# Local attention: norms and rotations a step behind the projections, products first on VectorE

## Chip, cores and metric

One core of a Trainium2 chip runs the whole program, a chain of eight transformer stages on 4096 tokens of 128 numbers. The metric is the device time of one launch in microseconds (us). The change concerns one stage, the two layers of local attention.

## The reference, cut to what matters

Each of two layers does, for 8 heads of 64 and windows of 64 tokens (each window sees itself and the one before it):

```python
h = shift_token(x)                       # half of the features come from the token before
q, k, v = split(h @ wqkv)                # 3 x 512 columns, as 8 heads of 64
q = l2norm(q) * qs;  k = l2norm(k) * ksc
q, k = rotary_xpos(q, k)                 # x*cos*scale + rotate_half(x)*sin*scale (k: /scale)
sim = einsum('bhwid,bhwjd->bhwij', 8 * bq, look_around(bk))
attn = softmax(where(mask, -max, sim))
x = x + einsum('bhwij,bhwjd->bhwid', attn, look_around(bv)) @ wo
```

## The kernel before, in words

`local_attention` (line 2041) is called once for each layer by `l1_ffn` (line 2031), between other phases; it runs alone, from a first barrier to a last one. The tokens are 32 tiles of 128 (`N = NT`), four to a sequence (`TPS`). Everything is float32 but the mask band. It is a software pipeline written out by hand: each engine has its own list, a loop over steps `at`, and in a step works on tiles of different age. Engines meet only by semaphores. In step `at` of the kernel before:

- TensorE (lines 2133 to 2220): projects q and k of tile `at` (line 2143, `h` times `w`); scores of tile `at-2` (band at line 2152, then 32 small products at 2159); projects v and vo (v a window earlier) of tile `at`; turns p of tile `at-3`, two halves (2170); turns q and k of tile `at-1` (2179); every fourth step the output product of a sequence (2199), eight passes; weighs v of tile `at-3` by p (2190).
- ScalarE (2222 to 2285): squares q and k of tile `at` (2228), takes o of tile `at-4` (2267), copies v (2234), four exponentials of tile `at-2` (2245), copies vo (2234), four more exponentials, copies q and k turned of tile `at-1` (2255, 2258).
- VectorE (2287 to 2349): sums of squares of q and k of tile `at` (2294, `total`); the row maxima of the scores of tile `at-2` (2311) and from them and `rn` the bias of the exponentials (2314); the products of q and k of tile `at` with the rotation tables, cos and sin in one instruction (2304); the two copies of turned p of tile `at-3` (2325); the reciprocal of the sums of the exponentials of tile `at-2` (2319); every fourth step the addition of the output (2331).
- GpSimd (2351 to 2404): scales p of tile `at-3` (2391); `rnorm`, the clamp (2365) and the power -1/2 (2367) of the sums of tile `at`; `rotate`, for q and for k two additions of 128x256 that bring product halves together (2379), and for k a factor (2384); every fourth step shift copies for a sequence two ahead (2358, 2359).

One step's normal order around the ring: projection, square, then VectorE's list. The program has 37 steps for 32 tiles (`N + 5`).

The results of projections, turns and output go through five PSUM banks. A list `order` (lines 2108 to 2114) numbers all these tasks in the order in which TensorE issues them, and task i uses bank i mod 5: it may be written when the task five before it has been emptied (`fill_wait`, line 2117). With eight tasks in a step, the second half of p waits for the q product's bank, turned q for the k product's, turned k for v, the next q for vo, the next k and v for the two halves of p; the output product, a ninth task, waits for vo of the same step. Buffers: `prod` holds one tile of products, so the products of a tile wait until the rotation of the tile before has read them (`prod_taken`, line 2302); `v` is a ring of four tiles, turned q of three, `ss` and `rn` of four, `turnable` of two.

Lines 2309 to 2314, in which the bias waits for the maxima and for `rn`:

```python
                dve.wait_ge(s_ready, n + 1)
                at_least(dve, exped, 2 * (n - 1))
                dve.tensor_reduce(nm[:, n % 2], ps_s[:], AX.X, ALU.max, negate=True)
                dve.drain()
                dve.wait_ge(rn_ready, n + 1)
                dve.tensor_tensor(bias[:, n % 2], nm[:, n % 2], rn[:, n % 4, 0:H].rearrange("p (i e) -> p e i", e=2), ALU.mult).then_inc(biased, 1)
```

Of the kernel before, what the change touches and what calls it, by code (L numbers as in the profile page):

```python
# [13 lines left out]
P = 128  # L14
NSEQ = 8
SEQ = 512
TPS = SEQ // P
# [2023 lines left out]
def local_attention(nc, yT, c, t, layer):  # L2041
# [3 lines left out]
    INNER = H * D  # L2045
    PAD = WINDOW
    N = NT
    BANKS, VRING, QRING = 5, 4, 3
    with ExitStack() as ctx:
        ph = Phase(nc, ctx, f"l1l{layer}")  # L2050
        w = ph.sb("w", [P, 3 * INNER])
# [7 lines left out]
        sq = ph.sb("sq", [P, 2, INNER])  # L2059
        ss, rn = ph.sb("ss", [P, 4, 2 * H]), ph.sb("rn", [P, 4, 2 * H])  # L2060
        turnable = ph.sb("turnable", [P, 2, 2, INNER])
        prod = ph.sb("prod", [P, 2, 2, INNER])
        qT = ph.sb("qT", [P, QRING, PAIRS, P])
        kT = ph.sb("kT", [P, 2, PAIRS, PAD + SEQ])
        v = ph.sb("v", [P, VRING, 2, INNER])
# [40 lines left out]
        clear(nc, ph.sems)  # L2106

        order = []
        for at in range(N + 5):
            order += [(kind, at - late) for kind, late in (("q", 0), ("k", 0), ("v", 0), ("vo", 0), ("pe0", 3), ("pe1", 3), ("qT", 1), ("kT", 1))  # L2110
                      if 0 <= at - late < N]
            if at >= 4 and (at - 4) % TPS == TPS - 1:
                order.append(("y", (at - 4) // TPS))
        where = {task: (i % BANKS, i // BANKS) for i, task in enumerate(order)}
        live = lambda n: 0 <= n < N

# [17 lines left out]
        def _(pe):  # L2134
# [64 lines left out]
                    mm = pe.matmul(ps, wo[:, i, :], oT[:, b % 2, i, :], start=(i == 0), stop=(i == PAIRS - 1))  # L2199
                mm.then_inc(full(task), 1)  # L2200

            for at in range(N + 5):
                if live(at):
                    project("q", at)
                    project("k", at)
                if live(at - 2):
                    scores(at - 2)
                if live(at):
                    project("v", at)
                    project("vo", at)  # L2210
                if live(at - 3):
                    turn_p(at - 3, 0)
                    turn_p(at - 3, 1)
                if live(at - 1):
                    turn("qT", at - 1)
                    turn("kT", at - 1)
                if at >= 4 and (at - 4) % TPS == TPS - 1:
                    output((at - 4) // TPS)
                if live(at - 3):
                    weigh(at - 3)  # L2220

        @block.scalar
        def _(act):
# [42 lines left out]
                    act.wait_ge(filled[bank], nth + 1)  # L2266
                act.copy(oT[:, b % 2, :, qt * P:(qt + 1) * P], ps_o[:]).then_inc(o_taken, 1)

            for at in range(N + 5):
                if live(at):  # L2270
                    square("q", at)
                    square("k", at)
                if live(at - 4):
                    take_o(at - 4)
                if live(at):
                    take_v("v", at)
                if live(at - 2):
                    exps(at - 2, 0)
                if live(at):
                    take_v("vo", at)  # L2280
                if live(at - 2):
                    exps(at - 2, 1)
                if live(at - 1):
                    take_turned("qT", at - 1)
                    take_turned("kT", at - 1)

        @block.vector
        def _(dve):
            def total(kind, n):
                which = 0 if kind == "q" else 1  # L2290
                dve.wait_ge(squared, 2 * n + which + 1)
                if which == 0:
                    at_least(dve, rn_ready, n - 3)
                dve.tensor_reduce(ss[:, n % 4, which * H:(which + 1) * H], sq[:, which, :].rearrange("p (h d) -> p h d", d=D), AX.X,  # L2294
                                  ALU.add).then_inc(summed, 1)
                if which == 1:
                    dve.drain().then_inc(ss_ready, 1)

            def products(kind, n):
                which, qt = (0 if kind == "q" else 1), n % TPS  # L2300
                task = (kind, n)
                at_least(dve, prod_taken, 2 * (n - 1) + which + 1)
                ps = take_wait(dve, task).rearrange("p (h d) -> p h d", d=D)
                dve.tensor_tensor(prod[:, which].rearrange("p a (h d) -> p a h d", d=D), ps.unsqueeze(1).to_broadcast([P, 2, H, D]),  # L2304
                                  tables[:, qt, which].unsqueeze(2).to_broadcast([P, 2, H, D]), ALU.mult).then_inc(prod_ready, 1)
                dve.drain().then_inc(free(task), 1)

            def maxima(n):
# [25 lines left out]
            for at in range(N + 5):  # L2334
                if live(at):
                    total("q", at)
                    total("k", at)
                if live(at - 2):
                    maxima(at - 2)
                if live(at):  # L2340
                    products("q", at)
                    products("k", at)
                if live(at - 3):
                    take_p(at - 3, 0)
                    take_p(at - 3, 1)
                if live(at - 2):
                    inverse(at - 2)
                if at >= 4 and (at - 4) % TPS == TPS - 1:
                    add_y((at - 4) // TPS)

        @block.gpsimd
        def _(pool):
# [17 lines left out]
            def rotate(kind, n):  # L2370
# [6 lines left out]
                out, straight, crossed = view(turnable[:, n % 2, which, :]), view(prod[:, which, 0, :]), view(prod[:, which, 1, :])  # L2377
# [15 lines left out]

            shifted(0)
            shifted(1)
            for at in range(N + 5):
                if live(at - 3):
# [238 lines left out]
```

## Time and profile before

| what | value |
|---|---|
| median of 3 runs | 3734.8 us (3731.42 to 3751.38) |
| the profiled execution | 3729.7 us, its span 3727.9 us |
| local attention, layer 0, stretch 1244.6 to 1630.0 | 385.4 us |
| local attention, layer 1, stretch 1764.0 to 2151.4 | 387.4 us |
| TensorE, VectorE, ScalarE, GpSimd busy in the span | 77%, 55%, 49%, 31% |

The profile is one execution. Times are us from the start of the span unless marked ns. PE is TensorE's products, PEld its weight loads, DVE VectorE, ACT ScalarE, POOL GpSimd, SP the engine that issues DMAs; L2314 is line 2314 of the kernel. A row of the timeline may merge equal neighbours (x4). In brackets stands how long the engine was idle before, and what released it; a name with a q (DVEq) is an engine's sequencer, as after a drain, and "issue" is idle time in which the profile shows nothing that was waited for. In steps of four the stage repeats itself, so one step and one output step show it.

### The profile page before, as it was taken

How to read it: one execution, taken by the hardware profiler on the slowest of the kernel's cores; microseconds unless marked ns; L12 is line 12 of the kernel's file. 1: busy time of each engine (PE TensorE's matmuls, PEld its weight loads, DVE VectorE, ACT ScalarE, POOL GpSimd, SP SyncE). 2: the span in 40 equal slices, each digit the busy share in tenths (PEclk: the TensorE clock that was granted, in tenths of full speed). 3: DMA queues.
4: the chain of work that ended last, by engine and by line, in shares of the span. 5: the costliest groups of instructions: out<-in, count | busy, mean ns of one | idle time of the engine just before them, and what ended most of it. 6: DMA issues, size and time to landing. Idle time of an engine off the chain costs nothing. (4 is left out here: it accounts for less than half of the span.)

```text
span 3727.9 us, 48528 instructions
## 1 busy us (share of the span) xinstructions
PE 2864.9 (77%) x15668; PEld 1356.7 (36%) x15668; DVE 2064.9 (55%) x3806; ACT 1811.3 (49%) x3830; POOL 1140.0 (31%) x1089
## 2 busy tenths in 40 slices
PE   6888866548888688867888766649997698886787
PEld 3588711212222344432444422434443122222433
DVE  3664367346773566633666523545555488863577
ACT  5617455415555566652666643322223067776222
POOL 0150323033432588810888600150000423300000
PEclk8988968757888899978999988869999589998799
DMA  1051000022220000000000000000000222200000
GB/s 37 23 85 13 3 0 0 5 55 53 53 54 2 20 1 1 2 7 19 1 1 1 1 7 5 1 27 1 0 0 10 51 53 53 48 7 1 22 0 23
DMA packets 87307, 69.65 MB, mean 19 GB/s; under 512 B 42936, under 2 KB 80592, under 8 KB 86832
## 3 DMA queue, kind: packets, MB, share of 16 engines
q1 hardware_dynamic: 87088, 66.93, 8.6%
q8 instruction: 113, 1.85, 0.2%
q14 instruction: 106, 0.87, 0.1%
HBM read 47.51 MB, written 19.40 MB: 18 GB/s over the span
## 5 line engine op out<-in xcount | busy, mean ns | idle before, releaser
L1277 DVE TENSOR_REDUCE l3a_mx<-l3a_psa 128x1 f32<-128x512 f32 x512 | 320.6, 685 | 107.0 <-PE l3a_psa L1126 103.4
L1216 ACT ACTIVATE l3a_pt<-l3a_pss 128x512 f32<-128x512 f32 x512 | 270.8, 602 | 93.3 <-PE l3a_pss L1136 89.9
L1274 DVE CUSTOM_DVE_ANT_0 l1a_psa<-l1a_psa,l1a_maskw 128x384 f32<-128x384 f32 (+3 forms) x512 | 239.1, 521 | 133.1 <-PE l1a_psa L1126 130.7
L2143 PE MATMUL l1l_psm<-l1l_w,l1l_h 128*128 128x512 f32 x512 | 260.8, 634 | 35.9 <-POOLq L2360 33.7
L1216 ACT ACTIVATE l1a_pt<-l1a_pss 128x256 f32<-128x256 f32 (+3 forms) x512 | 190.1, 449 | 156.8 <-PE l1a_pss L1136 154.2
L2245 ACT ACTIVATE l1l_p<-l1l_pss,l1l_bias,l1l_rn 128x128 f32<-128x128 f32 x512 | 228.0, 454 | 34.4 <-DVE l1l_bias L2314 16.9
L1711 ACT ACTIVATE l2fx_sg<-l2fx_psa 128x512 f32<-128x512 f32 (+1 forms) x136 | 81.3, 598 | 241.4 <-PE l2fx_psa L1656 241.4
L2367 POOL TENSOR_TENSOR l1l_rn<-l1l_ss,l1l_half 128x16 f32<-128x16 f32 x64 | 187.2, 2925 | 10.0 <-issue 9.4
L2379 POOL TENSOR_TENSOR l1l_turnable<-l1l_prod 128x256 f32<-128x256 f32 x256 | 180.4, 726 | 30.8 <-issue 30.5
L2294 DVE TENSOR_REDUCE l1l_ss<-l1l_sq 128x8 f32<-128x512 f32 x128 | 87.5, 686 | 156.4 <-ACT l1l_sq L2228 156.0
L1126 PE MATMUL l3a_psa<-l3a_kst,l3a_qst 48*128 48x512 bf16 x512 | 145.6, 425 | 26.2 <-DMA l3a_kst<-l3a_scratch 19.4
L2304 DVE TENSOR_TENSOR l1l_prod<-l1l_psm,l1l_tables 128x1024 f32<-128x1024 f32 x128 | 156.7, 1224 | 15.8 <-issue 12.7
L1126 PE MATMUL l1a_psa<-l1a_kst,l1a_qst 48*128 48x384 bf16 (+3 forms) x512 | 129.4, 367 | 35.8 <-DMA l1a_kst<-l1a_scratch 25.0
L1311 POOL TENSOR_SCALAR_AFFINE_SELECT l1a_pt<-l1a_pt 128x512 f32<-128x512 f32 x128 | 81.5, 637 | 233.3 <-ACT l1a_pt L1216 230.9
L1758 DVE TENSOR_TENSOR l2fx_lt<-l2fx_sg,l2fx_psb 128x512 f32<-128x512 f32 x128 | 88.0, 687 | 113.4 <-PE l2fx_psb L1656 107.3
L1136 PE MATMUL l3a_pss<-l3a_qst,l3a_kst 50*128 50x512 bf16 x512 | 126.1, 395 | 25.7 <-ACT l3a_pt L1216 23.6
L1151 PE MATMUL l3a_pso<-l3a_pt,l3a_v 128*32 128x512 f32 x1024 | 139.4, 619 | 0.0
L1136 PE MATMUL l1a_pss<-l1a_qst,l1a_kst 50*128 50x256 bf16 (+3 forms) x512 | 114.0, 342 | 30.8 <-ACT l1a_pt L1216 23.7
L1678 PE MATMUL l2fx_pso<-l2fx_gated,l2f_wo 128*128 128x512 f32 x256 | 132.2, 597 | 2.6 <-DVE l2fx_gated L1765 2.6
L2391 POOL TENSOR_TENSOR l1l_p<-l1l_p,l1l_r 128x1024 f32<-128x1024 f32 x64 | 121.4, 1897 | 41.4 <-DVE l1l_r L2319 30.8
L2143 PEld LDWEIGHTS l1l_psm<-l1l_w,l1l_h 128*128 128x128 f32 x512 | 89.0, 193 | 120.9 <-issue 75.8
L2234 ACT COPY l1l_v<-l1l_psm 128x512 f32<-128x512 f32 x128 | 75.2, 587 | 101.1 <-PE l1l_psm L2143 92.0
(531 smaller groups left out, 6443.7 us busy)
## 6 DMA issues: line engine op xcount, KB each, us to landing
l1a_scratch<-l1a_parts SPq DMA_DIRECT2D x8, 768.0 KB, 3.5
l1a_qst<-l1a_scratch SPq DMA_DIRECT2D x96, 64.0 KB
l1a_kst<-l1a_scratch SPq DMA_DIRECT2D x96, 64.0 KB
l3a_scratch<-l3a_parts SPq DMA_DIRECT2D x8, 768.0 KB, 3.4
l3a_qst<-l3a_scratch SPq DMA_DIRECT2D x96, 64.0 KB
l3a_kst<-l3a_scratch SPq DMA_DIRECT2D x96, 64.0 KB
l0t_w<-in_L_attn_toeplitz SPq DMA_DIRECT2D x32, 80.0 KB, 2.1
l_a_scratch<-l0d_tt SPq DMA_DIRECT2D x1, 2048.0 KB, 6.3
```

The costliest lines, as they stand in the source:

```text
L1126: pe.matmul(ps_a[:, (n * G + g) % RING, 0:width(qt)], qst[rows, s % NSTACK, i, qt * P:(qt + 1) * P], kst[rows, s % NSTACK, i, 0:width(qt)] ...
L1136: pe.matmul(ps_s[:, (n * G + g) % RING, q_from(kt):SEQ], kst[rows, s % NSTACK, i, kt * P:(kt + 1) * P], qst[rows, s % NSTACK, i, q_from(kt ...
L1151: mm = pe.matmul(ps_o[32 * g:32 * (g + 1), q_from(kt):SEQ], v[:, s % 2, kt, half * G + g, e, :, :].rearrange("p a d -> p (a d)"), pt[:, n ...
L1216: act.activation(pt[:, n % NPT, g, q_from(kt):SEQ], ps_s[:, (n * G + g) % RING, q_from(kt):SEQ], ACT.Exp, scale=SCALE).then_inc(exped, 1)
L1274: dve.tensor_tensor_reduce(ps_a[:, (n * G + g) % RING, 0:wd], ps_a[:, (n * G + g) % RING, 0:wd], maskw[:, SEQ - wd:], 1.0, -3e38, ALU.add, ...
L1277: dve.tensor_reduce(of, ps_a[:, (n * G + g) % RING, 0:wd], AX.X, ALU.max).then_inc(a_taken, 1)
L1678: pe.matmul(ps_o[:, r, :], O, gated[0:m, n % NBUF, :], start=(u == 0), stop=(u == NU - 1 and not more)).then_inc(out_done, 1)
L2143: mm = pe.matmul(ps, h[:, b % 2, first:first + P], w[:, part * INNER:(part + 1) * INNER], start=True, stop=True)
L2245: act.activation(p[:, n % 2, e, i, :], ps_s[:, e, i, :], ACT.Exp, bias=bias[:, n % 2, e, i:i + 1], scale=rn[:, n % 4, 2 * i + e:2 * i + e ...
L2304: dve.tensor_tensor(prod[:, which].rearrange("p a (h d) -> p a h d", d=D), ps.unsqueeze(1).to_broadcast([P, 2, H, D]), tables[:, qt, which ...
L2367: pool.tensor_tensor(rn[:, n % 4], ss[:, n % 4], half[:], ALU.pow).then_inc(rn_ready, 1)
L2379: tt = pool.tensor_tensor(out[:, :, u, :], straight[:, :, u, :], crossed[:, :, 1 - u, :], ALU.add)
```

## The change

It puts `rnorm` and `rotate` (GpSimd) one step behind the projections, moves every later task of all engines one step back with them, adds a step, doubles `prod`, gives `v` a fifth slot, and puts the products ahead of the maxima and the sums in VectorE's list. The products wait for the square of the same tile in place of the sums.

```diff
-    BANKS, VRING, QRING = 5, 4, 3
+    BANKS, VRING, QRING = 5, 5, 3
...
-        prod = ph.sb("prod", [P, 2, 2, INNER])
+        prod = ph.sb("prod", [P, 2, 2, 2, INNER])
...
-        for at in range(N + 5):
-            order += [(kind, at - late) for kind, late in (("q", 0), ("k", 0), ("v", 0), ("vo", 0), ("pe0", 3), ("pe1", 3), ("qT", 1), ("kT", 1))
+        for at in range(N + 6):
+            order += [(kind, at - late) for kind, late in (("q", 0), ("k", 0), ("v", 0), ("vo", 0), ("pe0", 4), ("pe1", 4), ("qT", 2), ("kT", 2))
                       if 0 <= at - late < N]
-            if at >= 4 and (at - 4) % TPS == TPS - 1:
-                order.append(("y", (at - 4) // TPS))
+            if at >= 5 and (at - 5) % TPS == TPS - 1:
+                order.append(("y", (at - 5) // TPS))
...
         @block.tensor
-                if live(at - 2):
-                    scores(at - 2)
+                if live(at - 3):
+                    scores(at - 3)
...
-                if live(at - 3):
-                    turn_p(at - 3, 0)
+                if live(at - 4):
+                    turn_p(at - 4, 0)
...
-                if live(at - 1):
-                    turn("qT", at - 1)
+                if live(at - 2):
+                    turn("qT", at - 2)
...
         @block.scalar
-                if live(at - 4):
-                    take_o(at - 4)
+                if live(at - 5):
+                    take_o(at - 5)
...
-                if live(at - 2):
-                    exps(at - 2, 0)
+                if live(at - 3):
+                    exps(at - 3, 0)
...
         @block.vector
-                at_least(dve, prod_taken, 2 * (n - 1) + which + 1)
+                at_least(dve, prod_taken, 2 * (n - 2) + which + 1)
+                dve.wait_ge(squared, 2 * n + which + 1)
...
-            for at in range(N + 5):
-                if live(at):
-                    total("q", at)
-                    total("k", at)
-                if live(at - 2):
-                    maxima(at - 2)
+            for at in range(N + 6):
                 if live(at):
                     products("q", at)
                     products("k", at)
                 if live(at - 3):
-                    take_p(at - 3, 0)
-                    take_p(at - 3, 1)
-                if live(at - 2):
-                    inverse(at - 2)
+                    maxima(at - 3)
+                if live(at):
+                    total("q", at)
+                    total("k", at)
+                if live(at - 4):
+                    take_p(at - 4, 0)
+                    take_p(at - 4, 1)
+                if live(at - 3):
+                    inverse(at - 3)
...
         @block.gpsimd
-            for at in range(N + 5):
-                if live(at - 3):
-                    scale(at - 3)
-                if live(at):
-                    rnorm(at)
-                    rotate("q", at)
-                    rotate("k", at)
+            for at in range(N + 6):
+                if live(at - 4):
+                    scale(at - 4)
+                if live(at - 1):
+                    rnorm(at - 1)
+                    rotate("q", at - 1)
+                    rotate("k", at - 1)
                 if at % TPS == TPS - 1 and at // TPS + 2 < NSEQ:
                     shifted(at // TPS + 2)
```

## Rows read from the trace of the kernel before

**Rows 1.** Stretch of the first layer: length, busy time of each engine (instructions), TensorE clock, DMA.

```profile
1244.60:1630.00 385.40, 313.69 (x2944) 183.32 (x2944) 223.63 (x296) 248.91 (x736) 294.47 (x270) 0.96 0.01 1
```

**Rows 2.** Timeline of a steady step: start, duration, engine, line, idle before and releaser.

```profile
1399.76 0.46 ACT L2245 ACTIVATE l1l_p<-l1l_pss,l1l_bias,l1l_rn 128x128 f32<-128x128 f32 x1 [0.19 <-issue]
...
1401.78 0.59 ACT L2234 COPY l1l_v<-l1l_psm 128x512 f32<-128x512 f32 x1 [0.15 <-issue]
...
1403.15 0.69 DVE L2325 COPY l1l_pT<-l1l_psm 128x512 f32<-128x512 f32 x1 [0.20 <-issue]
...
1404.41 0.20 DVE L2319 RECIPROCAL l1l_r<-l1l_s 128x8 f32<-128x8 f32 x1 [0.56 <-ACTq L2247]
...
1405.26 0.59 ACT L2258 COPY l1l_kT<-l1l_psm 128x512 f32<-128x512 f32 x1 [0.16 <-issue]
...
1406.14 0.60 ACT L2228 ACTIVATE l1l_sq<-l1l_psm 128x512 f32<-128x512 f32 x1 [0.30 <-PE l1l_psm L2143]
...
1406.78 0.69 DVE L2294 TENSOR_REDUCE l1l_ss<-l1l_sq 128x8 f32<-128x512 f32 x1 [2.16 <-ACT l1l_sq L2228]
...
1408.53 1.22 DVE L2311 TENSOR_REDUCE l1l_nm<-l1l_pss 128x8 f32<-128x1024 f32 x1 [0.21 <-PE l1l_pss L2159]
...
1409.83 0.17 DVE L2314 TENSOR_TENSOR l1l_bias<-l1l_nm,l1l_rn 128x8 f32<-128x8 f32 x1
...
1410.30 0.46 ACT L2245 ACTIVATE l1l_p<-l1l_pss,l1l_bias,l1l_rn 128x128 f32<-128x128 f32 x1 [0.19 <-issue]
...
1411.37 1.23 DVE L2304 TENSOR_TENSOR l1l_prod<-l1l_psm,l1l_tables 128x1024 f32<-128x1024 f32 x1 [0.21 <-issue]
```

**Rows 3.** Timeline of the output step that follows: output, weigh, the next q square.

```profile
1413.58 0.30 PEld L2199 LDWEIGHTS l1l_psm<-l1l_oT,l1l_wo 128*128 128x128 f32 x2
...
1417.22 1.01 PEld L2190 LDWEIGHTS l1l_pso<-l1l_pT,l1l_v 128*64 128x64 f32 x32 [0.76 <-issue]
...
1419.46 0.60 ACT L2228 ACTIVATE l1l_sq<-l1l_psm 128x512 f32<-128x512 f32 x1 [3.07 <-PE l1l_psm L2143]
```

**Rows 4.** Timeline of GpSimd: two early clamps with a scale, a later clamp, a rotation.

```profile
1297.83 0.25 POOL L2365 TENSOR_SCALAR l1l_ss<-l1l_ss 128x16 f32<-128x16 f32 x1 [0.26 <-issue]
...
1305.84 1.90 POOL L2391 TENSOR_TENSOR l1l_p<-l1l_p,l1l_r 128x1024 f32<-128x1024 f32 x1 [0.18 <-issue]
...
1307.99 0.25 POOL L2365 TENSOR_SCALAR l1l_ss<-l1l_ss 128x16 f32<-128x16 f32 x1 [0.26 <-issue]
...
1408.46 0.25 POOL L2365 TENSOR_SCALAR l1l_ss<-l1l_ss 128x16 f32<-128x16 f32 x1 [0.64 <-DVEq L2297]
...
1412.01 1.42 POOL L2379 TENSOR_TENSOR l1l_turnable<-l1l_prod 128x256 f32<-128x256 f32 x2 [0.23 <-issue]
```

**Rows 5.** Timelines: bias beside GpSimd's scale; gated mix (another stage), both engines.

```profile
1285.53 1.90 POOL L2391 TENSOR_TENSOR l1l_p<-l1l_p,l1l_r 128x1024 f32<-128x1024 f32 x1 [0.18 <-issue]
...
1286.13 1.32 DVE L2314 TENSOR_TENSOR l1l_bias<-l1l_nm,l1l_rn 128x8 f32<-128x8 f32 x1
...
606.24 1.07 POOL L832 TENSOR_TENSOR l0g_half<-l0a_k,l0g_pr 128x512 f32<-128x512 f32 x1 [7.50 <-DVEq L895]
...
606.25 1.61 DVE L899 TENSOR_TENSOR l0g_mix<-l0d_short,l0g_pr 128x512 f32<-128x512 f32 x1
```

**Rows 6.** Timeline of GpSimd in the fill of the first layer.

```profile
1249.92 0.25 POOL L2365 TENSOR_SCALAR l1l_ss<-l1l_ss 128x16 f32<-128x16 f32 x1 [3.95 <-DVEq L2297]
...
1257.82 0.25 POOL L2365 TENSOR_SCALAR l1l_ss<-l1l_ss 128x16 f32<-128x16 f32 x1 [0.19 <-issue]
```

**Rows 7.** Timeline of the first layer's drain: last squares, last exponentials, last addition.

```profile
1586.78 1.31 ACT L2228 ACTIVATE l1l_sq<-l1l_psm 128x512 f32<-128x512 f32 x2 [0.17 <-PE l1l_psm L2143]
...
1602.01 0.46 ACT L2245 ACTIVATE l1l_p<-l1l_pss,l1l_bias,l1l_rn 128x128 f32<-128x128 f32 x1 [2.51 <-DVE l1l_bias L2314]
...
1611.94 0.46 ACT L2245 ACTIVATE l1l_p<-l1l_pss,l1l_bias,l1l_rn 128x128 f32<-128x128 f32 x1 [3.91 <-DVE l1l_bias L2314]
...
1629.31 0.69 DVE L2331 TENSOR_TENSOR main_xnT<-main_xnT,l1l_psm 128x512 f32<-128x512 f32 x1 [8.45 <-PE l1l_psm L2199]
```

More of the change, by code:

```diff
@@ L2210, in _ @@
                     project("vo", at)
-                if live(at - 3):
-                    turn_p(at - 3, 0)
-                    turn_p(at - 3, 1)
-                if live(at - 1):
-                    turn("qT", at - 1)
-                    turn("kT", at - 1)
-                if at >= 4 and (at - 4) % TPS == TPS - 1:
-                    output((at - 4) // TPS)
-                if live(at - 3):
-                    weigh(at - 3)
+                if live(at - 4):
+                    turn_p(at - 4, 0)
+                    turn_p(at - 4, 1)
+                if live(at - 2):
+                    turn("qT", at - 2)
+                    turn("kT", at - 2)
+                if at >= 5 and (at - 5) % TPS == TPS - 1:
+                    output((at - 5) // TPS)
+                if live(at - 4):
+                    weigh(at - 4)
         @block.scalar
@@ L2272, in _ @@
                     square("k", at)
-                if live(at - 4):
-                    take_o(at - 4)
+                if live(at - 5):
+                    take_o(at - 5)
                 if live(at):
                     take_v("v", at)
-                if live(at - 2):
-                    exps(at - 2, 0)
+                if live(at - 3):
+                    exps(at - 3, 0)
                 if live(at):
                     take_v("vo", at)
+                if live(at - 3):
+                    exps(at - 3, 1)
                 if live(at - 2):
[L2282 to L2285, printed above, removed]
+                    take_turned("qT", at - 2)
+                    take_turned("kT", at - 2)
         @block.vector
@@ L2301, in products @@
                 task = (kind, n)
-                at_least(dve, prod_taken, 2 * (n - 1) + which + 1)
+                at_least(dve, prod_taken, 2 * (n - 2) + which + 1)
+                dve.wait_ge(squared, 2 * n + which + 1)
                 ps = take_wait(dve, task).rearrange("p (h d) -> p h d", d=D)
-                dve.tensor_tensor(prod[:, which].rearrange("p a (h d) -> p a h d", d=D), ps.unsqueeze(1).to_broadcast([P, 2, H, D]),
+                dve.tensor_tensor(prod[:, n % 2, which].rearrange("p a (h d) -> p a h d", d=D), ps.unsqueeze(1).to_broadcast([P, 2, H, D]),
                                   tables[:, qt, which].unsqueeze(2).to_broadcast([P, 2, H, D]), ALU.mult).then_inc(prod_ready, 1)
@@ L2332, in add_y @@
                 dve.drain().then_inc(free(task), 1)
-            for at in range(N + 5):
-                if live(at):
-                    total("q", at)
-                    total("k", at)
-                if live(at - 2):
-                    maxima(at - 2)
+            for at in range(N + 6):
                 if live(at):
@@ L2343, in _ @@
                 if live(at - 3):
-                    take_p(at - 3, 0)
-                    take_p(at - 3, 1)
-                if live(at - 2):
-                    inverse(at - 2)
-                if at >= 4 and (at - 4) % TPS == TPS - 1:
-                    add_y((at - 4) // TPS)
+                    maxima(at - 3)
[5 more added lines that the diff above has]
+                    take_p(at - 4, 1)
+                if live(at - 3):
+                    inverse(at - 3)
+                if at >= 5 and (at - 5) % TPS == TPS - 1:
+                    add_y((at - 5) // TPS)
         @block.gpsimd
@@ L2376, in rotate @@
                 view = lambda x: x.rearrange("p (h u d) -> p h u d", u=2, d=D // 2)
-                out, straight, crossed = view(turnable[:, n % 2, which, :]), view(prod[:, which, 0, :]), view(prod[:, which, 1, :])
+                out, straight, crossed = view(turnable[:, n % 2, which, :]), view(prod[:, n % 2, which, 0, :]), view(prod[:, n % 2, which, 1, :])
                 for u in range(2):
@@ L2395, in _ @@
             shifted(1)
-            for at in range(N + 5):
-                if live(at - 3):
-                    scale(at - 3)
-                if live(at):
-                    rnorm(at)
-                    rotate("q", at)
-                    rotate("k", at)
+            for at in range(N + 6):
+                if live(at - 4):
+                    scale(at - 4)
[3 more added lines that the diff above has]
+                    rotate("k", at - 1)
                 if at % TPS == TPS - 1 and at // TPS + 2 < NSEQ:
```

## The prediction, made before the changed kernel ran

> **What bounds the kernel now.** I read the stretches of time first: the first of the two local-attention layers takes 385 of the 3728 us, with TensorE busy 314 us, GpSimd 294 and ScalarE 249 [rows 1]. No engine is full, so the layer is a loop between engines, and the next view is the timeline of one step (one tile of 128 tokens) in the steady part. From one step's first exponential to the next it takes 10.54 us (1399.76 to 1410.30) [rows 2]. The reader is to follow one ring there. The q square starts at 1406.14; VectorE begins its list at 1406.78, its maxima at 1408.53 and the bias at 1409.83; its last copy of p starts 10.55 after the one at 1403.15, so at 1413.70, and ends at 1414.39. From that copy to the next q square (weigh, project) it is 1406.14 - 1403.84 = 2.30. In sum 0.64 + 7.61 + 2.30 = 10.55: VectorE's list, TensorE's two short pieces and the square close the ring.
>
> A second ring is almost as long, and it decides this case. ScalarE works in order: square q, ..., exponentials, copies of q and k turned, square q of the next step. From the first exponential to the end of the last copy it is 1405.85 - 1399.76 = 6.09, and with the 0.15 to 0.19 that it needs between instructions 6.26 to the next square [rows 2]. The exponentials wait for the bias. Now the bias ends 3.86 after the square, but the exponential starts at 4.16, since a copy of v held ScalarE (its idle time ahead of it is 0.19, put down to issue). So this ring is 4.16 + 6.26 = 10.42, only 0.13 short of the first; the square's idle 0.30 instead of 0.17 is that difference.
>
> Every fourth step has the output product, and is 13.32 (1406.14 to 1419.46): output starts at 1413.58, weigh at 1417.22, and from output's start to the next q square it is 5.88 [rows 2, 3].
>
> GpSimd is third: where it lags and waits for nothing its step is 10.16 (1297.83 to 1307.99) [rows 4]; in the steady part it waits a little for the sums.
>
> **The change, part by part.**
>
> 1. *VectorE's list: products ahead of maxima and sums.* Nothing is added but two waits for squares, which the sums made before at the same place; they cost nothing, as the first product starts where the first sum did (0.64 after the square). But the maxima, and with them the bias, now stand behind two products of 1.23 + 0.20 = 1.43 each [rows 2] instead of two sums that ended in time for maxima at 2.39 after the square. The bias ends at 0.64 + 1.43 + 1.43 + 1.30 + 0.17 = 4.97 after the square, 1.11 later than now. With 0.04 for the hand-over the first exponential starts at 5.01; the copy of v that held it is done before that. ScalarE's ring becomes 5.01 + 6.26 = **11.27**, and it is now the longest. The next square has to wait for it. What is queued behind the later exponentials on ScalarE: the copy of vo, the four later exponentials, the copies of q and k, the next squares, and by those the products.
>
> 2. *What TensorE gains.* The turns of p, q and k waited for the products (their banks); the k product then ends 3.30 after the square instead of 6.46 (1412.60), and the turned data are two steps old, so those waits go. The last copy of p still needs both products, maxima and sums done: 4.97 + 1.3 (sums) + 1.8 (two copies) = about 8.0, and with 2.30 back TensorE and VectorE are ready for the next square at 10.3. That is under 11.27, so the gain is covered by ScalarE: worth nothing.
>
> 3. *The output step.* Output takes the bank five tasks back, that of vo in the same step, which ScalarE empties between its two groups of exponentials: its copy ends 2.61 after the first exponential (1401.78 + 0.59 - 1399.76) and the drain adds about 0.16 [rows 2]. Now that is done before output's turn; after the change it is at 5.01 + 2.77 = 7.78 after the square, and TensorE has been ready since about 6.4. So the output step is 7.78 + 5.88 = **13.66**, 0.34 more than now: output gains nothing from being ready earlier. Four steps: 3 x 11.27 + 13.66 = 47.5, against 3 x 10.54 + 13.32 = 44.9.
>
> 4. *GpSimd a step behind.* Its work is the same instructions. No wait of its own remains but r (scale), which ends 4.85 after the first exponential (1404.41 + 0.20 - 1399.76) [rows 2]; scale starts near 4.9, the clamp 2.15 after scale's start and the rotation 3.55 after the clamp's [rows 4], so at 10.6 after the exponential or 4.4 after the next square. The bias reaches VectorE at 4.80: just then. Does that matter? The bias took 1.32 us instead of 0.17 where it met GpSimd's scale, and ended with it (1287.45 against 1287.43) [rows 5]; 4 of the 64 rows of this line did so, all in the fill of the layers, none in the steady part, where GpSimd computes its power. Between two engines' rows of instructions with both operands in SBUF, VectorE's waited out one GpSimd instruction and then went (606.25 with 1.61, beside GpSimd's 1.07) [rows 5]. The rotation is two instructions of 0.71. If the bias waits out the one under way it ends 0.15 later; if both, 0.84; if the meeting is missed, 0. I take 0.15, as in rows 5 the turn passed after one. In the step behind the extra shift copies of GpSimd it is some 0.4, and behind an output step 0.05. Four steps are then 48.2 (0: 47.5; both: 50.3).
> The Trainium skill (SBUF — State Buffer, "SBUF: two separate sides") says the port pair shared by VectorE and GpSimd is an exclusive lock, held for a whole instruction, which a VectorE instruction with two SBUF inputs needs. By that rule the bias pays up to one rotation instruction each step, as I took it; without it part 4 is 0. The trace agrees with the lock (1.32 us), and no row of this stretch shows a rotation holding it.
>
> 5. *Rings and DMAs.* prod doubled and a fifth v slot are memory only; neither was waited for in the steady part. No DMA is moved; the shift copies stay with the same step number, a step earlier relative to the rotation, and their bank of vo has long been filled.
>
> 6. *One more step per layer.* Fill: VectorE makes the products of tile 0 ahead of its sums, so GpSimd's first clamp comes 2.1 later than 1249.92 (estimate: one product and the wait for k's square), and then goes on at 7.9 per step (1249.92 to 1257.82) [rows 6]. The products of tile 3 wait for the rotation of tile 1, at 1252.0 + 7.9 + 3.55 + 3.1 (two rotations of 1.42 with a gap) = 1266.5; product, maxima and bias put the first exponential at 1269.3 and the square of tile 4 at 1275.6. Three steps of 11.27 without a meeting, then six groups: 1275.6 + 33.8 + 6 x 48.2 = 1598.6 for the square of tile 31, which is now at 1586.8: +11.8. Drain: now from that square to the layer's end it is 1630.0 - 1586.8 = 43.2 [rows 7]. After it: 5.1 to the exponentials of tile 28, three hand-overs (exponentials, copy of k, scores, maxima, bias) of 9.4, 9.3 and 9.9 (the last as 1602.01 to 1611.94), and 18.1 to the end [rows 7] make 51.8: +8.6.
>
> **Sum.** 11.8 + 8.6 = 20.4 per layer, 41 for two. The profiled execution took 3729.7 (span 3727.9 and 1.8 around it), so 3771 on its scale; it is 5 below the median of the runs shown, and I put the forecast at **3772**.
>
> **The rivals.**
>
> *Both halves of the rotation are waited out.* For it: nothing shows what happens between two rotation instructions 0.7 apart. Against: rows 5. Groups of 50.3 give 24 + 9 = 33 per layer: 3796.
>
> *ScalarE has slack after all, and VectorE's ring decides.* If the exponentials can start by 4.0 after the square, the step is 10.3, output steps 13.3, groups 44.1; -5 in six groups, -8 from the fill (the square of tile 7 is now at 1586.8 - 6 x 44.9 = 1317.4, by the walk 1309.4), +8.6 from the drain: about -4 per layer, some 3722, no change that can be told. Against: ScalarE's idle 0.30 ahead of the square.
>
> *The other side: the waits of TensorE and GpSimd set the step.* Its place is the turn of p and of q behind the products and the clamp behind the sums; with those gone, GpSimd's floor of 10.16 is the step [rows 4]. Groups of about 42 against 44.9 give -18, the fill -8, the drain +8.6: -17 per layer, 3696. It decides if ScalarE's ring is under 10.16, that is the exponential at most 3.9 after the square; I find 5.01. For it: TensorE does stand at those turns today.
>
> **How the numbers follow.** Forecast 0.72 (own range 3758 to 3782: no meeting gives 16 per layer, 3762; the fill is walked to about 2 us per layer); both halves 0.14; VectorE's ring 0.07; GpSimd's floor 0.04; beyond the range above, 0.03. The range 3755 to 3799 takes in the first two. Half a per cent, about 19 us, is what a measurement can tell from no change: slower 0.72 + 0.14 + 0.03 = 0.89, same 0.07, faster 0.04.
>
> **What would show it.** Right: first exponential to first exponential at 11.3 to 11.4, ScalarE's idle time ahead of the q square gone (0.17), VectorE idle instead; bias rows of 0.2 to 0.4 us beside a rotation; output behind the copy of vo; TensorE's waits for products gone; a 38th step. Wrong: steps under 10.6, or GpSimd without any wait ahead of scale.

## The result and the profile after

The changed kernel is slower: 3789.5 us (median of 4 runs, 3785.6 to 3801.6) against 3733.1 for the kernel before, a ratio of 1.0162 (1.0132 to 1.0192). A later repeat gave 3781.9 (6 runs), 1.0144 (1.0111 to 1.0176). The forecast was 3772. The profiled execution took 3788.25, its span 3786.5.

The attention stage, from the first shift copy of a layer to its last addition, is now 415.3 + 416.0 = 831.4 us, before 386.7 + 388.4 = 775.1: 56 of the 58.6 us between the two profiled executions. The rest of the program was 2955 and 2957. Over all profiled executions of this study that rest lies anywhere between 2945 and 2975, although no kernel changes its code, so below the stage is compared first and the timed median beside it. Each kernel has one profiled execution; only the changed kernel has two, whose stages are 831.4 and 830.1, so a difference of a few us between two stages is weak evidence by itself.

The stretches of the two layers after the change (columns as in [rows 1]) show the same work in a longer time, and a lower TensorE clock, 0.91 where [rows 1] have 0.96:

```profile
1242.60:1657.92 415.32, 318.21 (x2912) 193.01 (x2944) 221.78 (x296) 246.83 (x736) 295.19 (x272) 0.91 0.00 1
1793.39:2209.44 416.05, 317.10 (x2912) 191.62 (x2944) 222.23 (x296) 248.09 (x737) 295.15 (x272) 0.91 0.00 1
```

The step that answers to [rows 2], in the timeline of after:

```profile
1406.34 0.58 ACT L2258 COPY l1l_kT<-l1l_psm 128x512 f32<-128x512 f32 x1 [0.16 <-issue]
...
1407.09 1.09 ACT L2228 ACTIVATE l1l_sq<-l1l_psm 128x512 f32<-128x512 f32 x2 [0.17 <-issue]
...
1407.77 1.23 DVE L2305 TENSOR_TENSOR l1l_prod<-l1l_psm,l1l_tables 128x1024 f32<-128x1024 f32 x1 [2.08 <-ACT l1l_sq L2228]
...
1410.67 1.23 DVE L2312 TENSOR_REDUCE l1l_nm<-l1l_pss 128x8 f32<-128x1024 f32 x1 [0.21 <-issue]
...
1411.47 1.41 POOL L2380 TENSOR_TENSOR l1l_turnable<-l1l_prod 128x256 f32<-128x256 f32 x2 [0.23 <-issue]
...
1411.97 0.25 DVE L2315 TENSOR_TENSOR l1l_bias<-l1l_nm,l1l_rn 128x8 f32<-128x8 f32 x1
...
1412.26 0.46 ACT L2245 ACTIVATE l1l_p<-l1l_pss,l1l_bias,l1l_rn 128x128 f32<-128x128 f32 x1 [1.93 <-DVE l1l_bias L2315]
...
1415.26 1.36 PE L2190 MATMUL l1l_pso<-l1l_pT,l1l_v 128*64 128x64 f32 x32 [2.95 <-DVE l1l_pT L2326]
...
1416.55 3.41 PE L2143 MATMUL l1l_psm<-l1l_w,l1l_h 128*128 128x512 f32 x4
...
1418.66 0.60 ACT L2228 ACTIVATE l1l_sq<-l1l_psm 128x512 f32<-128x512 f32 x1 [0.33 <-PE l1l_psm L2143]
```

The reader is to see four things. First, ScalarE's ring: the square starts 0.17 after the copy of k, so it waits for nothing but its own engine, and VectorE stands 2.08 ahead of the products; the exponentials now wait 1.93 for the bias, where [rows 2] had 0.19. The first exponential comes 5.17 after the square. Second, the bias is 0.25 instead of 0.17: it comes 0.50 after the start of two rotations of 0.71, and ends with the first of them. Third, TensorE stands idle in one piece, 2.95 ahead of weigh. Fourth, what TensorE does after that piece is slow: weigh takes 1.36 and the four projections 3.41, where at the upper level of its clock (2.4 GHz) they take 1.15 and 1.98. The next square is therefore late by 0.33 instead of 0.17 and waits for TensorE.

The groups of instructions (busy, mean ns of one, then idle time just before them and its releasers) say the same of both layers, first of the kernel before:

```profile
L2170 PE MATMUL l1l_psm<-main_ident,l1l_p 128*128 128x128 f32 x512 | 82.3, 287 | 38.3 <-DVEq L2306 30.0 <-POOLq L2392 8.3
L2179 PE MATMUL l1l_psm<-main_ident,l1l_turnable 128*128 128x128 f32 x512 | 70.9, 281 | 57.7 <-DVEq L2306 52.7 <-POOLq L2385 4.3 <-POOLq L2381 0.7
L2190 PE MATMUL l1l_pso<-l1l_pT,l1l_v 128*64 128x64 f32 x2048 | 77.1, 231 | 32.5 <-DVE l1l_pT L2325 32.5
L2314 DVE TENSOR_TENSOR l1l_bias<-l1l_nm,l1l_rn 128x8 f32<-128x8 f32 x64 | 14.1, 220 | 6.3 <-issue 1.3
```

then of after:

```profile
L2245 ACT ACTIVATE l1l_p<-l1l_pss,l1l_bias,l1l_rn 128x128 f32<-128x128 f32 x512 | 227.4, 454 | 116.9 <-DVE l1l_bias L2315 103.7 <-PE l1l_psm L2170 5.6
...
L2190 PE MATMUL l1l_pso<-l1l_pT,l1l_v 128*64 128x64 f32 x2048 | 81.1, 238 | 113.0 <-DVE l1l_pT L2326 113.0
...
L2170 PE MATMUL l1l_psm<-main_ident,l1l_p 128*128 128x128 f32 x512 | 70.6, 283 | 7.0 <-POOLq L2393 7.0
...
L2179 PE MATMUL l1l_psm<-main_ident,l1l_turnable 128*128 128x128 f32 x512 | 67.3, 273 | 7.1 <-POOLq L2386 7.1
...
L2315 DVE TENSOR_TENSOR l1l_bias<-l1l_nm,l1l_rn 128x8 f32<-128x8 f32 x64 | 19.9, 311 | 5.2
```

TensorE's waits for the products (38.3 and 57.7 us, most of it DVEq) are gone, as the change does what it says; but the time was not gained. It stands now in one place, ahead of weigh (32.5 became 113.0), because weigh waits for the copies of p, and the next square waits for ScalarE.

How the lower clock shows in an output step, in the timeline of after (the last row is the square of tile 25):

```profile
1521.29 0.66 DVE L2315 TENSOR_TENSOR l1l_bias<-l1l_nm,l1l_rn 128x8 f32<-128x8 f32 x1
...
1524.77 5.37 PE L2199 MATMUL l1l_psm<-l1l_oT,l1l_wo 128*128 128x512 f32 x8 [3.14 <-ACTq L2235]
...
1532.31 0.60 ACT L2228 ACTIVATE l1l_sq<-l1l_psm 128x512 f32<-128x512 f32 x1 [4.26 <-PE l1l_psm L2143]
```

Output waits for the copy of vo (the sequencer of ScalarE at L2235), as forecast, and its eight passes then take 5.37, where in the output step of [rows 3] the timeline of the kernel before has 3.60:

```profile
1413.69 3.60 PE L2199 MATMUL l1l_psm<-l1l_oT,l1l_wo 128*128 128x512 f32 x8
```

That step, bias to bias, is 15.91 and one other 15.50; the other four of the stretch are 13.7 to 14.0. By stretches of 40 us (busy times of PE, PEld, DVE, ACT, POOL, then the granted clock) after runs so:

```profile
1300.00:1340.00 40.00, 31.70 (x290) 19.26 (x292) 23.45 (x32) 23.91 (x71) 33.20 (x32) 0.96 0.00 1
1340.00:1380.00 40.00, 31.50 (x279) 18.88 (x281) 22.71 (x32) 27.56 (x87) 29.04 (x28) 0.87 0.01 1
...
1460.00:1500.00 40.00, 30.52 (x293) 18.82 (x294) 23.75 (x33) 25.59 (x79) 30.77 (x31) 1.00 0.01 1
1500.00:1540.00 40.00, 31.33 (x275) 18.51 (x278) 21.79 (x29) 23.53 (x70) 29.10 (x28) 0.91 0.00 1
```

Over 1300 to 1580 the mean is 0.93; the kernel before has 1.00 there.

### The profile page after: what moved, and what is told of

The parts are those of the page before. It is cut to its first block and busy times, and to the rows that moved or that the text cites. A ratio compares the mean times of both kernels' runs of the same rounds, so it can differ in the third digit from the quotient of the medians.

```text
span 3786.5 us, 48440 instructions
## 1 busy us (share of the span) xinstructions
PE 2871.9 (76%) x15580; PEld 1377.1 (36%) x15668; DVE 2061.9 (54%) x3806; ACT 1804.9 (48%) x3830; POOL 1138.1 (30%) x1089
## 5 line engine op out<-in xcount | busy, mean ns | idle before, releaser
L2143 PE MATMUL l1l_psm<-l1l_w,l1l_h 128*128 128x512 f32 x512 | 278.8, 675 | 33.5 <-POOLq L2361 33.5
L2190 PE MATMUL l1l_pso<-l1l_pT,l1l_v 128*64 128x64 f32 x2048 | 81.1, 238 | 113.0 <-DVE l1l_pT L2326 113.0
L2143 PEld LDWEIGHTS l1l_psm<-l1l_w,l1l_h 128*128 128x128 f32 x512 | 97.2, 209 | 127.5 <-issue 87.8
L1101 POOL MEMSET l3a_kst<- 128x12288 bf16 x1 | 10.3, 10342 | 370.0 <-POOLq L50 370.0
```

The lines of the kernel that those rows point to most:

```text
L2143: mm = pe.matmul(ps, h[:, b % 2, first:first + P], w[:, part * INNER:(part + 1) * INNER], start=True, stop=True)
```

## The experiments

Steps below are counted from bias to bias in the steady part of the first layer; "undisturbed" are those in which TensorE ran at its upper level (2.4 GHz) and the bias took 0.17. Five kernels run a projection a second time; the second result overwrites the first with the same numbers. No work is left out in any kernel. The diffs are shortened: conditions, some arguments and helpers are left out.

### The depth alone, the order alone

Depth alone is the changed kernel with VectorE's list in the old order:

```diff
-                    products("q", at); products("k", at)
-                    maxima(at - 3)
                     total("q", at); total("k", at)
+                    maxima(at - 3)
+                    products("q", at); products("k", at)
```

Order alone is the kernel before with the products first, and with the wait for the squares that this needs:

```diff
-                    total("q", at); total("k", at)
+                    products("q", at); products("k", at)
                     maxima(at - 2)
-                    products("q", at); products("k", at)
+                    total("q", at); total("k", at)
...
                 at_least(dve, prod_taken, 2 * (n - 1) + which + 1)
+                dve.wait_ge(squared, 2 * n + which + 1)
```

Depth alone: 

> The changed kernel with VectorE's list in the order of the kernel before (sums, maxima, products); the depth, the rings and GpSimd's place stay changed. Theory (the order of VectorE's list costs the time, by ScalarE's ring): the bias is early again, a step is 10.5 us and an output step 13.3 as before; the deeper fill gains some 14 us per layer and the drain gives 9 back, so 3720 to 3735 us. Rival (the extra depth costs: one step more, colder TensorE): 3770 or more, with steps over 11.

Order alone: 

> The kernel before with only the order of VectorE's list changed (products, maxima, sums; the products wait for the squares); depth and rings as before. Theory (order): steps of 11.3 to 11.6 us, output steps of 13.7 to 14, the last exponentials later; 3760 to 3785 us. Rival (depth costs, order is free): 3725 to 3740 us. A third outcome, over 3800, would say that the single product buffer now holds the products back until the rotation, which starts later as GpSimd still waits for the sums.

Measured: depth alone 3729.2 (10 runs), ratio 0.9994 (0.9974 to 1.0014), stage 777.4, steps 10.6 and output steps 13.37. Order alone 3772.7, ratio 1.0123 (1.0091 to 1.0155), stage 823.4, steps 11.33 and output steps 13.72. So the list order carries the loss (stage +48), and the depth by itself costs 2, as the sum of three things. From the layer's start to the square of tile 7 it takes 64.6 and 61.7 in the two layers, where the kernel before has 73.0 and 71.6; from there to the square of tile 31 it takes 277.1 and 274.3 against 270.5 and 272.4; and the drain is 6 longer. Most of its steps are 10.6, as the one between these two bias rows, but six between 1300 and 1600 are 11.1 to 12.6, some with a bias of 0.71 beside a rotation, and its clock is 0.98 (the third number from the end of the window row):

```profile
1406.74 0.17 DVE L2315 TENSOR_TENSOR l1l_bias<-l1l_nm,l1l_rn 128x8 f32<-128x8 f32 x1
...
1417.34 0.17 DVE L2315 TENSOR_TENSOR l1l_bias<-l1l_nm,l1l_rn 128x8 f32<-128x8 f32 x1
...
1300.00:1580.00 280.00, 232.88 (x2222) 138.68 (x2246) 171.16 (x226) 187.61 (x555) 227.72 (x208) 0.98 0.01 1
```

Together they cost 56, and order alone has the granted clock at 0.99: 6 or so come from what the two do together. In this step of order alone, in the timeline of TensorE, its idle time is in two pieces, one ahead of the turns of p, one ahead of weigh, and weigh and projections run at the upper level:

```profile
1410.55 1.09 PE L2170 MATMUL l1l_psm<-main_ident,l1l_p 128*128 128x128 f32 x8 [1.62 <-POOLq L2393]
1411.48 1.04 PE L2179 MATMUL l1l_psm<-main_ident,l1l_turnable 128*128 128x128 f32 x8
1413.57 1.15 PE L2190 MATMUL l1l_pso<-l1l_pT,l1l_v 128*64 128x64 f32 x32 [1.05 <-DVE l1l_pT L2326]
1414.65 1.98 PE L2143 MATMUL l1l_psm<-l1l_w,l1l_h 128*128 128x512 f32 x4
```

### The maxima between the two products

If the late bias closes ScalarE's ring, one product less ahead of it should shorten the step by 1.43, down to TensorE's and VectorE's ring.

```diff
                     products("q", at)
-                    products("k", at)
                     maxima(at - 3)
+                    products("k", at)
                     total("q", at); total("k", at)
```

> The changed kernel with VectorE's list as product q, maxima, product k, sums. Theory: the maxima stand where the scores are just done (2.4 us after the square), the bias is as early as in the kernel before, product k and sums run beside the exponentials; ScalarE's ring is 10.4 us, VectorE's 10.4, and the output step starts at the copy of vo, 12.8 instead of 13.3; with the fill 3705 to 3725 us, faster than both. Rival (depth costs): 3760 or more. If the meeting of bias and rotation is what costs most, its bias rows are 0.17 us here, since GpSimd computes its power at that time.

Measured: 3746.7 (12 runs), ratio 1.0052 (1.0030 to 1.0074), stage 793.9. This missed. The output steps are 12.79, as forecast, and the undisturbed steps 10.60, 0.2 over it, but six steps between 1300 and 1600 are 12.1 to 13.85. One of these in the timeline of TensorE:

```profile
1471.55 1.06 PE L2179 MATMUL l1l_psm<-main_ident,l1l_turnable 128*128 128x128 f32 x8
1474.68 1.93 PE L2190 MATMUL l1l_pso<-l1l_pT,l1l_v 128*64 128x64 f32 x32 [2.07 <-DVE l1l_pT L2326]
1476.54 2.78 PE L2143 MATMUL l1l_psm<-l1l_w,l1l_h 128*128 128x512 f32 x4
```

Weigh takes 1.93 instead of 1.15 and the projections 2.78 instead of 1.98, right behind an idle piece of 2.07; the steps up to 1440 have the same piece and no such loss. In the stretches of 40 us the clock is 1.00 up to 1420 and 0.91 from 1460 on. This is what the sum of the prediction did not have, and the next runs test it.

### More work for TensorE: the clock by itself

If the late steps come from TensorE's clock, then giving TensorE more to do in each step should make the kernel faster; if they come from anything else it can only cost. In the last kernel the vo projection is issued twice, in the changed kernel both v projections are (0.86 us or 1.7 us a step at the upper level):

```diff
-                mm = pe.matmul(ps, h[...], w[...], start=True, stop=True)
+                for again in range(2 if kind == "vo" else 1):
+                    mm = pe.matmul(ps, h[...], w[...], start=True, stop=True)
```

Maxima between, vo twice: 

> The list with the maxima between the products (product q, maxima, product k, sums), and the projection of vo done twice. Theory (that list's steps of 10.6 and 12.8 us lost to falls of the clock): granted clock 1.00 in the steady part, 15 to 25 us less than the same list without it, 3715 to 3730, under the kernel before by a little. Rival (clock is not the cause of the long steps there): 3745 or more.

The changed kernel, v and vo twice: 

> The changed kernel with the projections of v and vo each done twice into the same bank (extra work of 2 us per step for TensorE, in the place where it waits later on; the second overwrites the first). Theory (a part of the loss is that TensorE, idle in longer pieces, is granted a lower clock): granted clock 1.00 through the steady part, no output steps over 14 us, squares that wait for TensorE no longer; 10 to 15 us less than the changed kernel, about 3775, although it does more. Rival (the order of the list is all, the clock's falls are covered): no gain, or a loss of up to 2 us per step (64 steps, 3790 to 3900).

The changed kernel again, beside them: 

> The changed kernel once more, beside the next ones on the same chip: 3780 to 3795 us; steps of 11.3 to 12, granted TensorE clock under 1.00 in several stretches of the steady part.

Measured: maxima between with vo twice 3731.6 (12 runs), ratio 0.9998 (0.9975 to 1.0021), stage 772.8, that is 21 less than without the second vo, as forecast; the time is just above the 3715 to 3730 expected, and no better than that of the kernel before. Its timeline of TensorE has a shorter idle piece ahead of weigh, and weigh and projections at the upper level:

```profile
1416.60 1.04 PE L2180 MATMUL l1l_psm<-main_ident,l1l_turnable 128*128 128x128 f32 x8
1419.18 1.15 PE L2191 MATMUL l1l_pso<-l1l_pT,l1l_v 128*64 128x64 f32 x32 [1.54 <-DVE l1l_pT L2327]
1420.26 1.98 PE L2144 MATMUL l1l_psm<-l1l_w,l1l_h 128*128 128x512 f32 x4
```

The changed kernel with v and vo twice: stage 823.5, the changed kernel again 830.1; granted clock 0.99 against 0.95 in 1300 to 1580, and no output step of the first layer over 14.04 (15.65 in the changed kernel again). Between the squares of tiles 7 and 31 it takes 290.1 and 292.0 in the two layers, the changed kernel again 294.1 and 297.1. Its time of 3774.5, ratio 1.0118 (1.0094 to 1.0142), beside 1.0144 (1.0111 to 1.0176) doesn't set the two apart; the stage does, by 7, where 10 to 15 were expected. In both pairs extra work made the stage shorter, which only the clock explains among the theories stated.

### The lock between the bias and GpSimd's rotation

GpSimd gets its step in another order: scale, the additions of q and k, then clamp and power, then the factor. The bias then comes while GpSimd computes its power, not while it rotates.

```diff
                 if which == 1:
+                    rnorm(n)
...
-                    rnorm(at - 1)
                     rotate("q", at - 1)
                     rotate("k", at - 1)
```

This alone: 

> The changed kernel with another order on GpSimd alone: scale, the additions for q and k, then clamp and power, then the factor of k. The power, which did not hold the bias up in the kernel before, now runs when the bias comes. Theory (the meeting of bias and rotation costs a part): bias rows 0.17 us in the steady part instead of 0.31 on average, 5 to 9 us less than the changed kernel, about 3780. Rival (the meeting hides, only order and clock count): no difference.

With v and vo twice as well: 

> The changed kernel with both: GpSimd's power moved under the bias and the projections of v and vo done twice. Theory (order, meeting and clock are three separate costs): steps of 11.3 us, output steps of 13.7 in nearly all of the steady part, bias rows 0.17; the two layers together 808 to 816 us against 830 of the changed kernel and 820 and 823 with one of the two; in all about 3765. Rival (both repairs act on the same loss): 820 us, no less than with one.

Measured, alone: 3774.7 (6 runs), ratio 1.0105 (1.0081 to 1.0129), stage 819.9, 10 less than the changed kernel beside it; the 64 bias rows take 12.3 us in place of 18.3 (19.9 in the first run of it). The clock stayed at 0.92. With both: stage 814.5, another 5 less, clock 1.00 over 1300 to 1580, in the first layer all bias rows 0.17 and all output steps 13.71 to 13.73. (In the second layer one bias of 1.04 meets GpSimd's factor for k and ends with it.) Its time is 3777.6 (4 runs), ratio 1.0116 (1.0077 to 1.0156), where about 3765 was expected: this missed, and the stage held, for the profiled execution spent 2964 outside the stage; why these runs were long there is not known. The window row of 1300 to 1580 (busy times, then the granted clock) of the changed kernel:

```profile
1300.00:1580.00 280.00, 220.31 (x2025) 132.62 (x2045) 157.81 (x211) 175.56 (x526) 210.88 (x195) 0.93 0.00 1
```

of order alone:

```profile
1300.00:1580.00 280.00, 218.30 (x2115) 129.93 (x2138) 160.95 (x219) 177.81 (x533) 214.76 (x197) 0.99 0.01 1
```

and of the kernel with both edits, where TensorE is busiest and its clock highest:

```profile
1300.00:1580.00 280.00, 255.67 (x2252) 147.25 (x2251) 160.68 (x218) 180.22 (x538) 217.58 (x201) 1.00 0.01 1
```

### ScalarE's ring cut shorter

If ScalarE's order closes the ring, taking one copy of 0.58 + 0.16 out of it should shorten the step by that, with the bias as late as ever. The copy of the turned k goes to VectorE, behind the reciprocal, where VectorE is idle:

```diff
@block.scalar
                     take_turned("qT", at - 2)
-                    take_turned("kT", at - 2)
...
@block.vector
                     inverse(at - 3)
+                if live(at - 2):
+                    take_k(at - 2)
```

> The changed kernel with the copy of turned k taken from ScalarE and put on VectorE, after the reciprocal; nothing else. Theory (ScalarE's ring from square through products, maxima, bias, exponentials and copies to the next square sets the step): the ring is shorter by one copy with its gap, 0.75 us, so steps of 10.5 to 10.7, output steps 13.7; the two layers 772 to 790 us, 3725 to 3745 in all. Rival (VectorE's longer way to the last copy of p, or TensorE, sets it): VectorE only gets more to do, steps stay at 11.3 or more, 3780 to 3800.

Measured: 3760.1 (5 runs), ratio 1.0096 (1.0063 to 1.0129). The undisturbed steps are 10.58 with output steps of 13.72, so the ring is what it was taken for: 11.33 - 0.74 = 10.59. The timeline of one:

```profile
1400.26 1.23 ACT L2228 ACTIVATE l1l_sq<-l1l_psm 128x512 f32<-128x512 f32 x2 [0.17 <-issue]
...
1405.14 0.17 DVE L2314 TENSOR_TENSOR l1l_bias<-l1l_nm,l1l_rn 128x8 f32<-128x8 f32 x1
...
1405.34 0.46 ACT L2245 ACTIVATE l1l_p<-l1l_pss,l1l_bias,l1l_rn 128x128 f32<-128x128 f32 x1 [1.35 <-DVE l1l_bias L2314]
...
1410.11 0.65 DVE L2333 COPY l1l_kT<-l1l_psm 128x512 f32<-128x512 f32 x1
...
1410.84 1.23 ACT L2228 ACTIVATE l1l_sq<-l1l_psm 128x512 f32<-128x512 f32 x2 [0.17 <-issue]
```

But the stage is 805.5 where 772 to 790 was expected. The step got shorter only where the clock is up; it is 0.95 in the mean, and many other steps are 10.7 to 12.1, the output steps up to 15.8.

### A list with what was learned

The sum of q stands ahead of the maxima, as there is time for it there, one product ahead of them and one behind; vo is issued twice to keep TensorE's idle piece short. The second kernel takes the copy of the turned k on VectorE as well.

```diff
-                    products("q", at); products("k", at)
+                    products("q", at); total("q", at)
                     maxima(at - 3)
-                    total("q", at); total("k", at)
+                    products("k", at); total("k", at)
```

> VectorE's list as product q, sum q, maxima, product k, sum k, with the projection of vo done twice: sum q fills the 0.45 us in which VectorE waited for the scores. Theory: VectorE's ring 10.2, ScalarE's 10.4 becomes the bound, output steps 12.8; the two layers 755 to 770 us, 3710 to 3728 in all. Rival (the copy of v, not VectorE, holds the step at 10.6): 770 to 775, no gain on the list without it.

With the copy on VectorE: 

> The kernel with sum q between and vo doubled, and besides the copy of turned k on VectorE as above. Theory: ScalarE's ring falls to 9.7, VectorE's of 10.2 and GpSimd's of 10.2 bound the step; the two layers 745 to 762 us, 3700 to 3720 in all, faster than both kernels. Rival: the copy on VectorE delays the next product, steps of 10.6 or more, 775 and up.

Measured: 3718.1 (12 runs), ratio 0.9963 (0.9942 to 0.9984), stage 760.7, steps 10.45; with the copy 3710.4 (12 runs), ratio 0.9951 (0.9933 to 0.9969), stage 749.7, steps 10.28 and output steps 12.84, clock 1.00. Both are faster than both kernels, 0.4 and 0.5% under the kernel before. The depth that the change brought is in both of them; its list order is not.

## Why the prediction held, and where it was short

1. **ScalarE's ring** was the cause, and its size was right: 11.27 forecast for an undisturbed step, 11.26 to 11.34 measured, in few steps of the changed kernel itself and in nearly all of the run with both edits; 10.58 with one copy less in it. Order alone gives +48 of the stage's 56.
2. **TensorE's gain is covered**: its waits for products went (96 us to 14 at the two turns) and came back ahead of weigh (32.5 to 113.0) and of output (1.4 to 31.6). Undisturbed steps are no longer for it, as said. That this cover has a price of its own was not seen; it is the term below.
3. **The output step**: 13.66 forecast, bound by the copy of vo; 13.72 measured in order alone and in the run with both edits, and the wait is at that copy.
4. **The meeting of bias and rotation**: 0.15 a step, 9 us over the two layers, was forecast; moving the power there takes 10 off without and 9 off with doubled projections. The size is right as a mean, the shape is not one value: a bias that came 0.50 after the rotations' start took 0.25, two at 0.85 took 0.57 and 0.59, and only one, which came at 0.68 with the first half nearly over, took 0.75 and waited out the second half too. So the bias mostly passes after the instruction under way, and the rival in which both halves are waited for each time falls. The rule of the Trainium skill (SBUF — State Buffer, "SBUF: two separate sides"), that the shared pair is held for the whole instruction, agrees for the rotation: the bias of 1521.29 took 0.66 and ended at 1521.95, the two rotations from 1520.52 of 1.41 at 1521.93. The kernel before showed a part of it already: of its four early bias rows that the prediction put down to the scale, two (0.95 and 0.89) ended with GpSimd's factor for k, a row of 1.04.
5. **Fill and drain**: the square of tile 4 was put at 1275.6 and came at 1274.53, that of tile 7 at 1309.4 and came at 1309.31, in a layer that began 0.7 earlier (1242.60 for 1243.29); the drain was 52.3 against 51.8.
6. **The sum** was 41; the stage took 56. The time of 3789.5 lies outside the range that the forecast gave for its own case (3758 to 3782); the wider range holds it only because it reaches up to the rival of the two halves (3796), which the rows of point 4 refute. So it is in part luck that the number came out inside it. Between the squares of tile 7 and tile 31 lie 296.4 us (1309.31 to 1605.66) in the first layer and 296.7 in the second, where six groups of 48.2 are 289.2: 7 for each layer, so nearly all of it is in the steady groups. The failing step is part 2: the gain "is covered by ScalarE: worth nothing". The gathered idle time costs something: TensorE's granted clock falls, and weigh, projections and output take longer. With v and vo issued twice these 24 steps take 290.1 and 292.0: 9 of the 15 are back against the repeat of the changed kernel, though the stage as a whole gives back only 7. With the power moved too, so that the bias meets no rotation, they take 287.1 and 288.3, where six groups of 47.5 are 285. Another 3 is the step of 11.33 for 11.27 and the output step of 13.72 for 13.66 (0.06 in 24 steps of two layers); where that comes from is not shown. The rest of the 15, some 3 to 5, is not taken apart, nor are the 2 outside the stage.

Of the rivals, VectorE's ring and GpSimd's floor fall with the steps of 11.3: VectorE stands idle 2.08 ahead of the products of q. Depth alone has the bias early, as they would have needed, and still no gain: its steps are 10.6, close to the 10.55 that the working on [rows 2] has for the ring of VectorE's list.

## What to carry to other kernels

Where two rings are close, moving work ahead of the one instruction that another engine waits for lengthens that engine's ring by as much as that instruction comes later, less the slack there was (here the bias came 1.11 later, and the ring went from 10.42 to 11.27): follow the ring of each engine that works in order, not only of the one that is named by the waits. Waits taken away from an engine that is not the bound don't vanish, they gather at its next wait; look there for what a longer idle piece does to that engine's speed. And a list is best filled so that each instruction stands just where its input is ready: the sum of q, put into the time that was free ahead of the maxima, shortened the step from 10.60 to 10.45; the stage went from 772.8 to 760.7, a part of which is the clock (0.99 and 1.00).

## What the runs showed of the hardware that was not expected

- TensorE's granted clock fell, from the upper level (2.4 GHz) towards the lower (1.2 GHz), in stretches of a kernel that keeps TensorE busy three quarters of the time: 0.93 over 1300 to 1580 in the changed kernel, where most of its idle time lies in one piece a step; 1.00 in the kernel before and 0.99 in order alone, where most steps have two or more (0.48, 0.87 and 0.59; 1.62 and 1.05). Total busy time doesn't set them apart: it is 220.3 us of that stretch in the changed kernel and 218.3 in order alone. In the changed kernel weigh or the projections were slow behind all six pieces of 2.95 to 3.63 ahead of weigh, and behind two of 2.18 and 2.19 (weigh of 1391.75 and 1342.82), but not behind nine others of 1.52 to 2.31. In the kernel with the maxima between, with pieces of 2.07, it kept its level in all steps from 1310 to 1440 and fell in some of the later ones (weigh 1.93 in place of 1.15). A long piece is not needed either: in depth alone (0.98) weigh took 1.98 at 1446.47 behind pieces of 0.99 and 0.89. So filling TensorE's idle time is shown to help, and which idle time makes the clock fall is not; why it falls in one step and not in the next was not tried.
- Doing a projection twice made a kernel faster: 21 us less in the stage (793.9 to 772.8) with vo twice, a ratio of 0.9998 (0.9975 to 1.0021) in place of 1.0052 (1.0030 to 1.0074), and the idle piece ahead of weigh 1.54 in place of 2.07.
- GpSimd's power of 2.93 us, an instruction with both operands in SBUF, held up no bias of the steady part. In the run with both edits the bias begins 0.34 after the power's start and is 0.17 long (in the kernel before, the bias of [rows 2] at 1409.83 is 0.97 into a power that began at 1408.86, and 0.17 too):

```profile
1412.73 2.93 POOL L2369 TENSOR_TENSOR l1l_rn<-l1l_ss,l1l_half 128x16 f32<-128x16 f32 x1 [0.15 <-issue]
1413.07 0.17 DVE L2316 TENSOR_TENSOR l1l_bias<-l1l_nm,l1l_rn 128x8 f32<-128x8 f32 x1
```

  By the same rule of the Trainium skill (SBUF — State Buffer, "SBUF: two separate sides") the bias would have waited 2.6 here, as it says that the pair is kept for the whole instruction; the measurement decides, and it is not so for this one. Why the power differs from the rotation (0.71), the factor for k (1.04) and the scale (1.90), which do hold up a bias, stays open.
